# Attention heads: a pair's results kept in the encoder's buffer and finished later, with the low row copied and the clip done by ScalarE, and 68 masks on GpSimd

## What was changed

The results of a head are copied straight into the encoder's buffer `encT`, and `heads2` goes. ScalarE copies the low row of the next head behind tile 8 of the current one, which VectorE did at the head's start. A finished pair's sums are inverted at tile 8 of the next even head, the division stands at tile 1 of the odd head behind it, ScalarE's clip (a Relu of the negated value) and exponential behind its tile 3, and the combination at tile 9. Masks of VectorE are those of tiles 3 and 9 in even heads and 2, 5 and 9 in odd heads, 20 in all; GpSimd has the other 68 of 88.

```diff
@@ -171,13 +171,16 @@
 
     TP = [view(o + b * NP, N) for o in (oST, oE) for b in range(2)]
     PP = [view(o + b * NP, N) for o in (oPT, oE + 2 * NP) for b in range(2)]
-    BY_VECTOR = (3, 7)
-    BY_POOL = [k for k in range(NT) if k not in BY_VECTOR]
+    BY_VECTOR = ((3, 9), (2, 5, 9)) * (HEADS // 2)
+    BY_POOL = [[k for k in range(NT) if k not in mine] for mine in BY_VECTOR]
+
+    def given(h, k, tiles_of):
+
+        return sum(len(tiles_of[i]) for i in range(h)) + sum(1 for i in tiles_of[h] if i <= k)
 
     HEAD_BANKS = 5
     low = ps[:, 5 * 512:5 * 512 + N]
     sums = QKT[:, 0:N]
-    heads2 = view(oE + 4 * NP, N)
     neg = view(oXA, N)
     inv = neg
     by_node = view(oXA + 1408, 2 * NT).rearrange("p (u k) -> p u k", u=2)
@@ -454,8 +457,8 @@
             e.memset(QKT[:, N:NP], 1.0).then_inc(S["pads_ready"], 1)
 
             for h in range(HEADS):
-                for i, k in enumerate(BY_POOL):
-                    e.wait_ge(S["t_ready"], h * len(BY_POOL) + (i + 1))
+                for k in BY_POOL[h]:
+                    e.wait_ge(S["t_ready"], given(h, k, BY_POOL))
                     e.tensor_tensor(out=TP[k % 4], in0=TP[k % 4], in1=maskT[:, k, 0:N], op=ALU.add).then_inc(S["t_masked"], 1)
 
 
@@ -823,31 +826,45 @@
                     e.wait_ge(S["p_used"], NT * (h - 1))
                 e.activation(WS[b][:, :, b * HD:(b + 1) * HD], Wh[:, :, h * HD:(h + 1) * HD], ACT.Copy).then_inc(S["wh_staged"], 1)
                 for k in range(NT):
-                    if k in BY_VECTOR:
-                        e.wait_ge(S["t_masked_own"], h * len(BY_VECTOR) + (BY_VECTOR.index(k) + 1))
+                    if k in BY_VECTOR[h]:
+                        e.wait_ge(S["t_masked_own"], given(h, k, BY_VECTOR))
                     else:
-                        e.wait_ge(S["t_masked"], h * len(BY_POOL) + (BY_POOL.index(k) + 1))
+                        e.wait_ge(S["t_masked"], given(h, k, BY_POOL))
                     ring_free(e, S["p_used"], h, k)
                     e.activation(PP[k % 4], TP[k % 4], ACT.Exp, bias=ed2[:, k, h:h + 1]).then_inc(S["p_exp"], 1)
                     if k == 1 and h:
                         keep_head(h - 1)
-                if h >= 2 and b == 0:
-                    elu(h // 2 - 1)
+                    if k == 3 and h >= 3 and b:
+                        elu(h // 2 - 1)
+                    if k == 8 and h < HEADS - 1:
+                        keep_low(h + 1)
 
             def keep_head(h):
                 b = h % 2
                 e.wait_ge(S["p_used"], NT * (h + 1))
                 if b == 0 and h:
-                    e.wait_ge(S["enc_ready"], h // 2)
+                    e.wait_ge(S["sums_out"], 48 * (h // 2 - 1) + 32)
                 mine, other = slice(b * HD, (b + 1) * HD), slice((1 - b) * HD, (2 - b) * HD)
                 for c, (a, z) in enumerate(CHUNKS):
                     e.activation(sums[mine, a:z], head_bank(h, c)[other, 0:z - a], ACT.Copy).then_inc(S["head_kept"], 1)
-                    e.activation(heads2[mine, a:z], head_bank(h, c)[mine, 0:z - a], ACT.Copy).then_inc(S["head_kept"], 1)
+                    e.activation(encT[mine, h // 2, a:z], head_bank(h, c)[mine, 0:z - a], ACT.Copy).then_inc(S["head_kept"], 1)
 
             def elu(pair):
+                e.wait_ge(S["ev_b"], pair + 1)
+                if pair:
+                    e.wait_ge(S["enc_ready"], pair)
+                e.activation(neg, encT[:, pair, 0:N], ACT.Relu, scale=-1.0).then_inc(S["ev_c"], 1)
                 e.wait_ge(S["ev_c"], pair + 1)
-                e.activation(neg, neg, ACT.Exp).then_inc(S["ev_exp"], 1)
-
+                e.activation(neg, neg, ACT.Exp, scale=-1.0).then_inc(S["ev_exp"], 1)
+
+            def keep_low(h):
+                e.wait_ge(S[f"ab{h % 2}_in"], 32 * (h // 2 + 1))
+                if h:
+                    e.wait_ge(S["t_ready"], given(h - 1, NT, BY_POOL))
+                    e.wait_ge(S["t_own"], given(h - 1, NT, BY_VECTOR))
+                e.activation(low, AB[h % 2][1], ACT.Copy).then_inc(S["low_ready"], 1)
+
+            keep_low(0)
             for h in range(HEADS):
                 head(h)
             keep_head(HEADS - 1)
@@ -1285,49 +1302,37 @@
             def divide(pair):
 
                 e.wait_ge(S["inv_in"], 32 * (pair + 1))
-                e.tensor_tensor(out=heads2, in0=heads2, in1=inv, op=ALU.mult).then_inc(S["ev_b"], 1)
-                clip(pair)
+                e.tensor_tensor(out=encT[:, pair, 0:N], in0=encT[:, pair, 0:N], in1=inv, op=ALU.mult).then_inc(S["ev_b"], 1)
 
             def divide_last(pair):
                 e.wait_ge(S["head_kept"], 12 * (pair + 1))
                 e.reciprocal(sums, sums).then_inc(S["inverses"], 1)
                 e.wait_ge(S["inverses"], pair + 1)
-                e.tensor_tensor(out=heads2, in0=heads2, in1=sums, op=ALU.mult).then_inc(S["ev_b"], 1)
-                clip(pair)
-
-            def clip(pair):
-                e.wait_ge(S["ev_b"], pair + 1)
-                if pair > 0:
-                    e.wait_ge(S["enc_ready"], pair)
-                ts(neg, heads2, 0.0, None, ALU.min).then_inc(S["ev_c"], 1)
+                e.tensor_tensor(out=encT[:, pair, 0:N], in0=encT[:, pair, 0:N], in1=sums, op=ALU.mult).then_inc(S["ev_b"], 1)
 
             def elu(pair):
 
                 e.wait_ge(S["ev_exp"], pair + 1)
                 dst = encT[:, pair, 0:N]
-                e.scalar_tensor_tensor(out=dst, in0=neg, scalar=-1.0, in1=heads2, op0=ALU.add, op1=ALU.max).then_inc(S["enc_ready"], 1)
+                e.scalar_tensor_tensor(out=dst, in0=neg, scalar=-1.0, in1=dst, op0=ALU.add, op1=ALU.max).then_inc(S["enc_ready"], 1)
 
             def head(h):
                 b = h % 2
                 e.wait_ge(S[f"ab{b}_in"], 32 * (h // 2 + 1))
-                if h:
-                    e.wait_ge(S["t_ready"], h * len(BY_POOL))
-                e.tensor_copy(low, AB[b][1]).then_inc(S["low_ready"], 1)
                 e.wait_ge(S["low_ready"], h + 1)
                 for k in range(NT):
                     ring_free(e, S["p_exp"], h, k)
                     e.scalar_tensor_tensor(out=TP[k % 4], in0=AB[b][0], scalar=ed8[:, k, h:h + 1], in1=low,
-                                           op0=ALU.add, op1=ALU.max).then_inc(S["t_own" if k in BY_VECTOR else "t_ready"], 1)
-                    if k - 1 in BY_VECTOR:
-                        n = BY_VECTOR.index(k - 1) + 1
-                        e.wait_ge(S["t_own"], h * len(BY_VECTOR) + n)
+                                           op0=ALU.add, op1=ALU.max).then_inc(S["t_own" if k in BY_VECTOR[h] else "t_ready"], 1)
+                    if k - 1 in BY_VECTOR[h]:
+                        e.wait_ge(S["t_own"], given(h, k - 1, BY_VECTOR))
                         T = TP[(k - 1) % 4]
                         e.tensor_tensor(out=T, in0=T, in1=maskT[:, k - 1, 0:N], op=ALU.add).then_inc(S["t_masked_own"], 1)
 
                     if h >= 2 and (b, k) in FINISH:
                         FINISH[b, k](h // 2 - 1)
 
-            FINISH = {(0, 5): invert, (0, 9): divide, (1, 0): elu}
+            FINISH = {(0, 8): invert, (1, 1): divide, (1, 9): elu}
             for h in range(HEADS):
                 head(h)
             for finish_pair in (divide_last, elu):
```

## The computation

```python
Wh = jnp.einsum('nf,hfd->hnd', x, W)
e = jax.nn.leaky_relu(e_src[:, :, None] + e_dst[:, None, :], ALPHA)
e = jnp.where(adj[None] > 0, e, NEG)
att = jax.nn.softmax(e, axis=-1)
h = jnp.einsum('hnm,hmd->hnd', att, Wh)
h = jax.nn.elu(h)
enc = jnp.transpose(h, (1, 0, 2)).reshape(x.shape[0], -1)
out = jax.nn.relu(enc @ W1.T + b1)
...
```

## Baseline

| what | us |
|---|---|
| median of 3 runs (1786.95 to 1792.26) | 1791.34 |
| the profiled execution's own time | 1789.83 |
| its span in the profile | 1788.0 |
| low rows copied by VectorE, L1315, 8 of them | 12.6 |
| clips by VectorE, L879, 4 of them (three of 3.30, the last 0.87) | 10.8 |
| divisions by VectorE, L1288, 3 of them | 7.5 |
| combinations of the elu by VectorE, L1308, 4 of them | 7.7 |
| exponentials of the tiles by ScalarE, L831, 88 of them | 123.8 |

### Profiler output for the unedited kernel

The page is one execution under the profiler, slowest core; times in us unless marked ns, Lnnn a source line. Parts: engine busy times, 40 slices in busy tenths (PEclk is TensorE's granted clock), DMA queues, the critical chain, the costliest instruction groups (busy, mean ns, idle before and its releaser), DMA issues.

```text
span 1788.0 us, 13538 instructions
## 1 busy us (share of the span) xinstructions
PE 1388.4 (78%) x3942; PEld 668.3 (37%) x3956; DVE 1444.6 (81%) x2093; ACT 1091.7 (61%) x1721; POOL 661.4 (37%) x491
## 2 busy tenths in 40 slices
PE   7999989869999511988789998478983009888796
PEld 3444445434444200553334443234551004443342
DVE  6645666369999999765969999999969979889843
ACT  3202225379999699735999999867353016575631
POOL 0000002135666365301546656520000019898830
PEclk9999999999999765999889998779987559999999
DMA  7602322100021000001011113004032110211201
GB/s 296 224 0 97 117 92 65 66 0 1 17 66 63 1 0 0 1 33 47 1 33 33 49 33 126 24 1 146 33 120 105 47 65 31 78 48 38 76 1 62
DMA packets 30144, 104.38 MB, mean 58 GB/s; under 512 B 4945, under 2 KB 5841, under 8 KB 29945
## 3 DMA queue, kind: packets, MB, share of 16 engines
q1 hardware_dynamic: 30072, 103.56, 16.6%
HBM read 97.69 MB, written 5.86 MB: 58 GB/s over the span
## 4 chain that ended last, share of the span: by engine, by line
DVE 44%; PE 30%; issue 10%; POOL 8%; ACT 5%; DMA 2%; SPq 0%; ACTq 0%; DVEq 0%; POOLq 0%
DVE ps L1063 11%; DVE arena L1063 10%; POOL arena L459 7%; DVE arena L1253 7%; PE ps L1353 6%; PE ps L1379 4%; PE ps L1585 4%; PE ps L1426 4%; DVE ps L1175 2%; PE ps L1487 2%; PE ps L1396 2%; PE ps L1677 1%; PE ps L1448 1%; DVE arena L1168 1%; DVE arena L1177 1%
## 5 line engine op out<-in xcount | busy, mean ns | idle before, releaser
L1353 PE MATMUL ps<-arena 128*128 128x512 f32 x814 | 360.4, 599 | 13.8 <-ACT arena L641 10.4
L450 POOL TENSOR_SCALAR arena<-arena 128x1 f32<-128x1 f32 x192 | 190.5, 992 | 294.4 <-ACT arena L565 292.6
L565 ACT ACTIVATE arena<-arena 128x1354 bf16<-128x1354 f32 x192 | 273.5, 1425 | 8.4 <-POOL arena L444 2.4
L1063 DVE SCALAR_TENSOR_TENSOR ps<-arena 128x1354 f32<-128x1354 f32 x168 | 274.0, 1631 | 0.5
L1063 DVE SCALAR_TENSOR_TENSOR arena<-arena 128x1354 bf16<-128x1354 f32 x168 | 272.8, 1624 | 0.5
L573 ACT ACTIVATE arena<-arena 128x1354 bf16<-128x1354 f32 x192 | 270.8, 1410 | 0.0
L1677 PE MATMUL ps<-arena 128*128 128x512 f32 x528 | 217.0, 570 | 45.5 <-ACT arena L831 27.6
L1353 PEld LDWEIGHTS ps<-arena 128*128 128x128 f32 x814 | 155.8, 192 | 207.8 <-issue 191.9
L451 POOL TENSOR_SCALAR arena<-arena 128x1 f32<-128x1 f32 x192 | 225.1, 1173 | 18.6
L459 POOL TENSOR_TENSOR arena<-arena 128x1354 f32<-128x1354 f32 x72 | 221.6, 3107 | 27.5 <-DVE arena L1319 27.5
L1585 PE MATMUL ps<-arena 128*128 128x512 f32 x396 | 189.8, 630 | 21.3 <-ACT arena L630 18.2
(11 more groups left out here) (193 smaller groups left out, 1906.4 us busy)
## 6 DMA issues: line engine op xcount, KB each, us to landing
arena<-adjT_blocks SPq DMA_DIRECT2D x44, 704.0 KB, 4.2
arena<-score_rows SPq DMA_DIRECT2D x24, 677.0 KB, 4.4
arena<-adj_rows SPq DMA_DIRECT2D x22, 704.0 KB, 4.5
arena<-adjT_rows SPq DMA_DIRECT2D x22, 704.0 KB, 5.5
arena<-L_gnn_U SPq DMA_DIRECT2D x4, 1024.0 KB, 8.1
x_spill<-arena SPq DMA_DIRECT2D x1, 2816.0 KB, 9.1
arena<-x_spill SPq DMA_DIRECT2D x1, 2816.0 KB, 12.1
out<-arena SPq DMA_DIRECT2D x2, 1280.0 KB
```

The lines of the kernel that those rows point to most:

```text
L450: step(e.tensor_scalar(ge[:, c], signs[:, c], float(N), mid[:, c], ALU.add, ALU.mult))
L565: e.activation(ACT_SCRATCH[0], E[:, t, :], ACT.Sign, bias=mid[:, t:t + 1], accum_out=signs[:, t:t + 1]).then_inc(S["act_sum"], 1)
L1063: e.scalar_tensor_tensor(out=OWN_SCRATCH[passes[0] % 2], in0=E[:, t, :], scalar=mid[:, t:t + 1], in1=E[:, t, :], op0=ALU.is_gt, op1=ALU.mu ...
L1353: last = e.matmul(acc, lhs[:, k, :], rhs[:, k, :], start=(k == 0), stop=(k == NT - 1 and not last_open))
```

## A guess before measuring

The prediction took GpSimd's masks in the eight heads as the bound. With a pair at about 59.5 us, three finishing pairs giving back some 10 us and the first about none, it summed 1791 less 9 to 1782 us, range 1770 to 1793.

## Measured

New time over old: 0.990, so faster.

The changed kernel takes 1771.31 us (median of 4 runs, 1768.67 to 1773.76) where the kernel before takes 1789.34 us beside it: a ratio of 0.990, 95% interval 0.988 to 0.992, so 18.0 us less. The prediction was 1782 us: the side is right, the gain is twice the forecast one.

A forecast was written before the change was run, and what follows sets the result against it.

The forecast's parts named there:

- GpSimd's masks set the pace: In the eight heads, 88 tiles: GpSimd's masks are the bound, 221.6 us busy, while TensorE needs only 217.0 us.
- the idle time named: GpSimd in the eight heads before the change: 27.5 us idle, all of it waiting for VectorE's row.
- the wait for ScalarE's exponential: At row 0 of each odd head: this wait, which stopped the row and with it GpSimd, goes.
- VectorE's total falls by about 11 us: Eight low copies (12.6 us) and three large clips (about 9.9 us) removed, four masks (about 11 us) added.
- GpSimd's 68 masks take about 216 us: In the heads: 68 masks at 3.03 us, about 206 us, raised to 216 us for VectorE's two-input work.
- the length of a pair behind the change, 59.5 us: Steady pair of heads: expected at about 59.5 us where it took 62.70 us.
- the some 10 us that three pairs give back: Three finishing pairs of heads together: some 10 us saved.
- 1.5 us of waiting at each of seven boundaries: Between heads: GpSimd waits while ScalarE copies the low row behind tile 8's exponential, ahead of row 0; about 10 us.
- some 30 us of VectorE in an odd head: Odd heads from the third on: 11 rows, three masks, division and combination on VectorE, almost half of 62.70 us.
- The first pair, forecast at no change: First pair of heads: gives back about none.
- The tail's clip on ScalarE hides: Tail: the extra ScalarE clip hides behind 16.02 us of products that don't need the last pair.

## Afterwards

### Why the forecast gain was too small

The main cause of the measured 18 us is that the finish of a pair (inversion, division, clip, exponential, combination) no longer stands in one serial piece between an even and an odd head. With the moved finish alone, masks and low copy as they were, the kernel took 1771.82 us beside 1788.26 us for the one before; with everything of the change but the moved finish (its places, its buffer and ScalarE's clip as before) it took 1788.4 us. GpSimd, whose masks set the pace, sat idle 20.7 us inside the heads before and 7.0 us after.

- That GpSimd's masks set the pace, and that its idle time was lost at the finish: right. Of the idle time named, 27.5 us, 6.8 us were the wait for the first row of all, which no finish could give back.
- That the wait for ScalarE's exponential goes: right, though the forecast had it ahead of row 0 of each odd head and it stood ahead of row 1 (GpSimd idle for 3.04 us). Another 2.3 us a pair stood ahead of the even head's last row, behind division and clip, and 1.0 us behind the inversion, which waited for the sums from DRAM; these went too. It needs two things at once. With the clip on ScalarE but the finish in its old places the kernel took 1789.7 us, no gain, as row 1 then waits 5.07 us for ScalarE's two functions. With the new places but the clip on VectorE it took 1783.85 us (ratio 0.996), as a clip of 3.30 us stands on the path.
- VectorE's total falls by about 11 us: right. Its busy time in the heads went from 215.4 to 203.1 us. What the low copy and the masks add to it was worth nothing in itself: with the low copy put back on VectorE the kernel took 1773.96 us, with the 16 old masks 1769.93 us.
- GpSimd's 68 masks take about 216 us: near, 219.7 us measured.
- The step that failed is the length of a pair behind the change, 59.5 us, and with it the some 10 us that three pairs give back: a pair takes 57.4 us, and three give back 15.9 us. Two terms led there. The first is 1.5 us of waiting at each of seven boundaries: the gaps are 0.39 or 0.40 us each, 2.7 us in all. GpSimd's mask of tile 10 lasts 4.09 us there, not 2.76, as VectorE's mask of tile 9 runs beside it; the forecast had put this slowing into the 216 us and then counted the gap that it fills as well. The second is some 30 us of VectorE in an odd head, taken for the pace of the whole pair. The odd head does take 29.83 us from its row 0 to the next head's (1548.79 to 1578.62), but that is luck: VectorE is busy for 26.9 us of it and GpSimd for 28.4 us, and the even head takes 27.61 us (1521.18 to 1548.79). The forecast's own sum for GpSimd was the better one: 216 us of masks and 10 us of gaps are 226 us, 16 us less than the 242.3 us before, and 226.7 us was measured (219.7 and 7.0).
- The first pair, forecast at no change, loses 2.1 us: from row 0 of head 0 to row 0 of head 2 it went from 52.75 to 54.87 us. The new masks do most of that, where there is no finish to win from: with the finish alone moved these heads took 52.76 us (1465.73 to 1518.49), with only the 16 old masks put back into the change 53.34 us (1469.24 to 1522.58), with the new masks and the low copy back on VectorE 55.30 us (1469.63 to 1524.93).
- Left out was the end. From row 0 of head 6 to the last product it went from 73.19 to 63.57 us, 4.3 us more than a steady pair gains. Of these, 1.8 us are GpSimd's. Its last mask ended 65.8 us behind that row before (1647.08 to 1712.90) and 58.7 us after (1636.03 to 1694.73), 7.1 us less where a pair gains 5.3. Counted from row 0 to row 0 a pair hides this, as the next head's row 0 started 3.3 us before GpSimd's last mask ended in the old kernel and starts 1.3 us before in the new one. The other 2.5 us are TensorE's, which ended 5.9 us behind the last exponential before and 3.4 us after. In the last odd head of the kernel before it stood idle for 4.89 us, until 1693.82 us, waiting for the copies that free its banks; its granted clock fell in this idle time and was 0.50 (1.2 GHz, the lower of its two levels) until 1699.7 us. It ran 9 products in these 5.9 us and 55 in the 20.6 us behind them at a clock of 1.00, so by estimate from the two rates the lower clock cost 2.5 us. In the changed kernel the wait was 2.73 us and the clock 1.00 from there to the last product. No run holds the clock apart from the wait.
- The tail's clip on ScalarE hides: right, with 1.6 us to spare (1717.59 to 1719.21).

Three pairs 15.9, the end 4.3, the first pair 2.1 the other way: 18.1 us, as measured in the heads.

### What to carry to other kernels

Where a serial epilogue of small steps on three engines stands between two rounds of a pipeline, spread its steps over the tiles of the next round, into a buffer that the next round does not write (here the buffer was not tried by itself), and look that no two of them stand back to back on the engine that feeds the slowest one. Before shifting tiles from a busy engine to a less busy one, look whether the two slow each other: a mask moved from GpSimd to VectorE freed 2.76 us and cost about 1.3 us there. Take the length of a round from the busy and idle time of the engine that paces it, not from another engine's load. When a cost of overlap is put into an engine's busy time, don't count the gap that it fills once more.

### What the runs showed of the hardware

VectorE's operations with both inputs in SBUF and GpSimd's masks run one after the other, not at once. In the changed kernel VectorE's division starts at 1551.86 us while a mask runs from 1550.49 us; it lasts 2.82 us, and the mask behind that one lasts 4.09 us:

```profile
1551.86 2.82 DVE L1305 TENSOR_TENSOR arena<-arena 128x1354 f32<-128x1354 f32 x1
```

```profile
1553.21 4.09 POOL L462 TENSOR_TENSOR arena<-arena 128x1354 f32<-128x1354 f32 x1
```

A mask on GpSimd lasts 2.76 us alone; the excess of the 68 masks, 219.7 less 68 times 2.76, is 32 us, or 24 times 1.33 us, where VectorE has 20 masks, three divisions and three combinations of this kind beside them. On VectorE a mask lasts 1.56 us where it starts first and up to 3.83 us where it doesn't. VectorE's rows, whose second input is in PSUM, are not touched: in the kernel before a row takes 1.61 us at 1615.09 us, where GpSimd is idle, and 1.61 us at 1632.73 us, where a mask runs. The Trainium skill (SBUF — State Buffer, Who interferes with whom) says that such an operation of VectorE and a GpSimd operation that reads SBUF take a shared pair of ports in turn, whichever starts first, and the other waits in full; the trace agrees, with 4.09 against 2.76 us.

The clip, one input and a constant, shows the same: 3.30 us while a mask runs (the clip put back on VectorE), 0.87 us where GpSimd is idle (the finish as before):

```profile
1615.56 3.30 DVE L892 TENSOR_SCALAR arena<-arena 128x1354 f32<-128x1354 f32 x1
```

```profile
1614.28 0.87 DVE L893 TENSOR_SCALAR arena<-arena 128x1354 f32<-128x1354 f32 x1
```

So a step that is short by itself can wait for most of its neighbour's length, and ScalarE's 1.32 us for the same clip was the cheaper one.
